# Outer products, states and query products laid out as head, value, key in a retention and mixture-of-experts layer

**Profile.** The page is one execution under the profiler, slowest core; times in us unless marked ns, Lnnn a source line. Parts: engine busy times, 40 slices in busy tenths (PEclk is TensorE's granted clock), DMA queues, the critical chain, the costliest instruction groups (busy, mean ns, idle before and its releaser), DMA issues.

```text
span 71.7 us, 1192 instructions; the slowest of 8 cores (69.1 to 71.7 us)
## 1 busy us (share of the span) xinstructions
PE 57.5 (80%) x332; PEld 45.5 (63%) x332; DVE 42.1 (59%) x122; ACT 39.2 (55%) x131; POOL 36.9 (52%) x59
## 2 busy tenths in 40 slices
PE   0150699968999609999599999999999999999900
PEld 0110688514782305899499988878888877879900
DVE  0040289979999999689989658651800223134350
ACT  5220003769951784465778888642836637838540
POOL 3040004699999936975101459565196465766100
PEclk9999999999999995599999999999999999999999
DMA  0867999950000000000000000000000000000012
GB/s 1 222 82 223 258 321 317 308 162 21 0 0 0 0 0 5 0 5 9 0 0 0 0 0 0 0 0 0 9 5 0 0 0 0 0 0 9 21 53 73
DMA packets 2214, 3.77 MB, mean 53 GB/s; under 512 B 512, under 2 KB 1536, under 8 KB 2208
## 3 DMA queue, kind: packets, MB, share of 16 engines
q1 hardware_dynamic: 2208, 3.70, 18.0%
HBM read 3.43 MB, written 0.26 MB: 52 GB/s over the span
## 4 chain that ended last, share of the span: by engine, by line
PE 52%; DVE 23%; DMA 8%; issue 6%; ACT 4%; POOL 2%; SPq 2%; DVEq 0%; ACTq 0%; POOLq 0%
DMA wv_in<-in_wv 8%; PE bank_a L565 7%; PE bank_c L552 7%; PE bank_s L565 6%; PE bank_u L497 3%; DVE qs L793 3%; PE bank_u L498 3%; PE bank_u L499 3%; DVE ret_f L821 3%; DVE ret L800 3%; ACT y_sq L666 3%; PE bank_g L497 2%; PE bank_s L457 2%; PE bank_y L497 2%; DVE qk L773 2%
## 5 line engine op out<-in xcount | busy, mean ns | idle before, releaser
L699 ACT ACTIVATE cbc<-bank_c 128x256 f32<-128x256 f32 x16 | 6.2, 385 | 7.8 <-PE bank_c L552 7.4
L944 DVE TENSOR_TENSOR hid<-bank_u,part 128x256 f32<-128x256 f32 x8 | 3.4, 425 | 11.2 <-POOL part L1064 7.6
L723 POOL TENSOR_TENSOR kv<-qk,v 128x512 f32<-128x512 f32 x6 | 6.7, 1142 | 6.2 <-ACT v L601 6.2
L457 PE MATMUL bank_s<-kv,mask 128*128 128x512 f32 x16 | 9.1, 680 | 0.9 <-POOL kv L723 0.9
L1064 POOL TENSOR_TENSOR part<-sil,cbc 128x256 f32<-128x256 f32 x8 | 5.8, 729 | 4.8 <-ACT cbc L699 4.8
L565 PE MATMUL bank_a<-d_centred,hid 128*128 128x128 f32 x36 | 6.9, 291 | 0.0
L1064 POOL TENSOR_TENSOR hid<-part,cbc 128x256 f32<-128x256 f32 x8 | 5.8, 732 | 2.1 <-ACT cbc L699 2.1
L552 PE MATMUL bank_c<-comb_t,sel 32*128 32x256 f32 x16 | 6.1, 379 | 0.0
L497 PE MATMUL bank_u<-xm_hi,w_up 128*128 128x256 f32 x18 | 5.9, 328 | 0.0
L457 PEld LDWEIGHTS bank_s<-kv,mask 128*128 128x128 f32 x16 | 2.8, 214 | 4.6 <-POOL kv L723 2.4
L565 PE MATMUL bank_s<-d_centred,hid 128*128 128x128 f32 x36 | 5.7, 286 | 0.0
(11 more groups left out here) (171 smaller groups left out, 161.4 us busy)
## 6 DMA issues: line engine op xcount, KB each, us to landing
d_in<-in_downs SPq DMA_DIRECT2D x1, 640.0 KB, 8.4
g_in<-in_gates SPq DMA_DIRECT2D x1, 584.0 KB, 10.3
u_in<-in_ups SPq DMA_DIRECT2D x1, 576.0 KB, 11.7
rot<-in_rotation SPq DMA_DIRECT2D x1, 512.0 KB, 6.3
x<-in_x SPq DMA_DIRECT2D x2, 128.0 KB, 2.8
x<-in_x SPq DMA_DIRECT2D x1, 256.0 KB, 6.6
result<-x SPq DMA_DIRECT2D x2, 128.0 KB, 1.7
w_in<-in_qk SPq DMA_DIRECT2D x1, 192.0 KB, 2.6
```

Of the source, the lines that this page charges most:

```text
L457: m = mm(bank_state[h][:, :], before, kv[b][r][h][:, :], start=(r == 0), stop=(r == R - 1))
L699: activate(cbc[j][:, :], bank_c[:, 0:N], Copy).then_inc(sems["cbc_done"], 1)
L723: return engine.tensor_tensor(kv[b][r][h][:, :].rearrange("p (h u v) -> p h u v", u=DH, v=DH), k.unsqueeze(3).broadcast_to([P, HH, DH, DH] ...
L944: tt(dst[:, :], bank_up[(b * UNITS + n) % 2][:, 0:N], other[:, :], ALU.mult).then_inc(up_used(b, n)[0], 1)
```

**Starting point.**

- median of 3 runs: 72.48 us (71.95 to 72.86)
- profiled execution: span 71.7 us on the slowest core; cores 69.1 to 71.7 us
- TensorE matmuls: 57.5 us busy, 80%
- VectorE: 42.1 us busy, 59%
- ScalarE: 39.2 us busy, 55%
- GpSimd: 36.9 us busy, 52%
- mean granted clock of TensorE: 0.974 on the slowest core, 0.970 to 0.998 on the others

**Reference program.**

```python
b, s, d = x.shape                       # 16, 256, 128
h, dh, _ = WQ.shape                     # 16 heads of 8
Q = jnp.einsum('bsd,hud->bshu', x, WQ)
K = jnp.einsum('bsd,hud->bshu', x, WK)
V = jnp.einsum('bsd,hud->bshu', x, WV)
Q = xpos_rotate(Q)
K = xpos_rotate(K)
QK = jnp.einsum('bihd,bjhd->bhij', Q, K)
scale = 1.0 - 2.0 ** (-5.0 - jnp.arange(h, dtype=jnp.float32))
D = decay_mask(s, scale)                # scale ** (i - j) for i >= j, else 0
R = jnp.einsum('bhij,bjhd->bihd', QK * D[None], V)
R = group_norm(R.reshape(b, s, d), gamma, beta, h)
y = R @ WO
```

**Patch.** kv, the states in PSUM and qs are laid out as (head, value, key) instead of (head, key, value). So the elements over which the key sum goes stand side by side for `reduce`, and eight elements (32 bytes) apart for the matmuls of `reduce_pe`, where each matmul read runs of eight before. `apply` becomes one instruction for each r, two in place of one. In `outer` the operand repeated along the innermost dimension is the value in place of the key.

```diff
@@ reduce_pe
-                terms = qs[b][h][:, :, :].rearrange("p r (n u v) -> p r n u v", u=DH, v=DH)
-                dst = sum_bank(b, h).rearrange("p (r n v) -> p r n v", r=R, v=DH)
+                terms = qs[b][h][:, :, :].rearrange("p r (m u) -> p r m u", u=DH)
+                dst = sum_bank(b, h).rearrange("p (r m) -> p r m", r=R)
                 for u in range(DH):
-                    m = mm(dst, ident[:, :], terms[:, :, :, u, :], start=(u == 0), stop=(u == DH - 1))
+                    m = mm(dst, ident[:, :], terms[:, :, :, u], start=(u == 0), stop=(u == DH - 1))
@@ outer
-                kv[b][r][h][:, :].rearrange("p (h u v) -> p h u v", u=DH, v=DH),
-                k.unsqueeze(3).broadcast_to([P, HH, DH, DH]), values.unsqueeze(2).broadcast_to([P, HH, DH, DH]), ALU.mult)
+                kv[b][r][h][:, :].rearrange("p (h v u) -> p h v u", u=DH, v=DH),
+                k.unsqueeze(2).broadcast_to([P, HH, DH, DH]), values.unsqueeze(3).broadcast_to([P, HH, DH, DH]), ALU.mult)
@@ apply
-                tt(qs[b][h][:, :, :].rearrange("p r (n v) -> p r n v", v=DH),
-                   heads(bank_state[h][:, :]).unsqueeze(1).broadcast_to([P, R, HH * DH, DH]),
-                   qk[b][:, :, half(h)].unsqueeze(3).broadcast_to([P, R, HH * DH, DH]), ALU.mult).then_inc(sems["qs_done"], 1)
+                for r in range(R):
+                    i = tt(qs[b][h][:, r, :].rearrange("p (n v u) -> p n v u", v=DH, u=DH),
+                           bank_state[h][:, :].rearrange("p (n v u) -> p n v u", v=DH, u=DH),
+                           heads(qk[b][:, r, half(h)]).unsqueeze(2).broadcast_to([P, HH, DH, DH]), ALU.mult)
+                i.then_inc(sems["qs_done"], 1)
@@ reduce
-                nc.vector.tensor_reduce(ret[b][:, h, :, :].rearrange("p r (n v) -> p (r n) v", v=DH),
-                                        qs[b][h][:, :, :].rearrange("p r (n u v) -> p (r n) v u", u=DH, v=DH),
+                nc.vector.tensor_reduce(ret[b][:, h, :, :].rearrange("p r m -> p (r m)"),
+                                        qs[b][h][:, :, :].rearrange("p r (m u) -> p (r m) u", u=DH),
                                         AX, ALU.add).then_inc(summed(b, h)[0], 1)
```

**Estimate beforehand.** Sequence 0's way to its experts was taken to bound the kernel: VectorE's sum and group norm, then TensorE's transposes. 72.5 - 0.1 (VectorE) + 0.8 (TensorE) = 73.2 us, range 71.8 to 74.4; about 72.3 if the strided read doesn't slow TensorE.

**Outcome.** New time over old: 1.011, so slower.

The changed kernel takes 73.17 us (median of 4 runs, 73.06 to 73.54) beside 72.44 us before (71.95 to 72.86). The ratio is 1.011, 95% interval 1.006 to 1.016: slower by about 0.7 us, clear of the noise, and within 2%. The profiled execution took 73.19 us, its slowest core has a span of 71.1 us, and the cores lie at 70.1 to 71.1 us.

What follows compares the result with a forecast made beforehand.

Steps and rivals of the forecast that it cites:

- A shift ahead of 37 us reaches the end: Sequence 0's way to its experts: TensorE is full after 37 us, so a shift there reaches the end.
- VectorE's key sum falls from 2.0 to about 1.2 us: VectorE's key sum of 1024 elements: side by side, about 1.2 us in place of 2.02, 0.8 less, twice.
- TensorE takes over the slow read: In reduce_pe: if the strided read limits TensorE, held somewhat likelier than not, 3.9 us in place of 2.1.
- Little of the gain on VectorE reaches the end, 0.1 to 0.2 us: VectorE behind its key sums: waits for GpSimd's operations take most of the gain, leaving 0.1 to 0.2 us.
- The split apply adds 0.07 us four times: VectorE's apply, split in two instructions: adds perhaps 0.07 us, four times.
- TensorE's slower sums cost 0.8 us at the end, all of it from sequence 1, while sequence 0's pays for itself by the clock: reduce_pe: sequence 0 delays add_near about 0.7 us, but prefix may fall from 1.92 to 1.2; sequence 1 0.6 to 1.0 late.
- A way to 74.3 us: Sequence 0's late sum on TensorE: the full 1.8 us is paid behind it and the clock still falls, giving 74.3 us.

**Why the prediction came out near, and where its sum was wrong.**

The main cause of the measured 0.7 us is two costs of about equal size. The first: applying the queries to the states in two VectorE instructions in place of one, four more in all, cost 0.3 us outside the span of any core. Device time minus longest span is 2.10 to 2.12 us in every kernel with 126 VectorE instructions, in either layout, and 1.79 to 1.82 us with 122 or 120. The second: TensorE's matmuls, which now read elements 32 bytes apart, cost 0.3 us within the span. With this read alone the longest span averaged 71.35 us in place of 71.03, and the kernel was slower by 0.5% (1.0046, 1.0012 to 1.0081). With only VectorE's and GpSimd's side changed the longest span was 71.08 us, 0.05 more, and the ratio 1.0068 (1.0027 to 1.0110). So 0.3, 0.3 and 0.05 us make the 0.7; the two ratios add up to the measured 1.011 too, each uncertain by 0.004.

Point by point:

- *A shift ahead of 37 us reaches the end.* Right. Measured from VectorE's first operation of the rotation of queries and keys, on cores whose TensorE clock didn't fall, the first transpose of the expert input came after 24.2 to 24.3 us before and after 25.3 to 25.4 with the change, 1.1 us later, and the end after 60.9 to 61.2 and 62.0 to 62.1 us, 0.9 later (one core of the changed kernel was 0.3 us behind the others at the first point and 0.2 at the second).
- *VectorE's key sum falls from 2.0 to about 1.2 us.* Right as measured, 2019 to 1214 ns, but the working behind it leaves a term out. At the rate of the short sum, 0.54 us for 384 elements, 1024 would take 1.45 us. The two sums in order, 384 and 1024 elements, fit 1.05 ns an element and a fixed 0.14 us; only with that fixed part does the forecast come out, and its 1.8 ns an element for the strided read too, which is 2.0 ns without.
- *TensorE takes over the slow read.* Right, and in size: its two sums went from 2.05 and 2.23 us to about 3.9 us each. The starts of the 16 passes are 0.23 us apart, before 0.11, which is 1.8 ns for each of the 128 columns, against VectorE's 2.02 us / 1024 = 2.0 ns an element at the same step of 32 bytes. The Trainium skill, "SBUF — State Buffer", section "Door 1: The DMA port swizzle", says that consecutive accesses to one 16-byte line run at full bandwidth and that each access to a new line pays. The traces agree on both engines: at 32 bytes every element is on a new line. The change took that read from VectorE and gave it to TensorE.
- *Little of the gain on VectorE reaches the end, 0.1 to 0.2 us.* Right for sequence 0 up to its group norm: with TensorE's read put back, the second half of the dots product lasted 1.62 us beside a GpSimd operation, in place of 0.28, and the group norm started 0.2 us earlier for 0.8 us gained. Over the whole kernel the faster sums were worth more, but the next point spent it: with the split alone the mean span of all cores grew by 0.5 us (70.82 beside 70.32), with split and faster sums it was where it had been (70.17 beside 70.20).
- *The split apply adds 0.07 us four times.* This is the step that failed. The instructions themselves cost little more (two of 683 ns, overlapping to 1.28 us, for one of 1213 ns), but behind them VectorE stood idle for 0.45 us with its data ready, and the device time grew by 0.3 us outside the span. Splitting alone made the old kernel slower by 0.8% (1.0083, 1.0043 to 1.0122).
- *TensorE's slower sums cost 0.8 us at the end, all of it from sequence 1, while sequence 0's pays for itself by the clock.* The mechanism was right, the sizes were not: together they measured 0.3 us on the slowest core. From the first rotation to the end, every core of the old kernel with this read took 61.9 to 62.1 us. Without it, four cores that kept the clock took 60.9 to 61.2 us and four that lost it 62.0 to 62.1. So the read costs 0.9 us on a core that kept its clock, 0.4 from sequence 1 and the rest from the late group norm of sequence 0, and nothing on one that had lost it, since the longer sum keeps TensorE from idling 2.3 us ahead of the group norm's transposes and the clock no longer falls behind it. The slowest of eight had a low mean clock in 21 of 23 runs of the kernel before, so it had paid most of this already; that the 0.3 us left come of all eight cores being that long now, and not some, is argued and not shown. Seven matmuls on zeros in that gap, in the old kernel, made it faster by 1.0% (0.990, 0.987 to 0.994).
- *A way to 74.3 us.* It needed the clock to fall still, behind the late sum. It didn't: the mean clock was 0.989 or more on every core in all four runs of the changed kernel.

So the prediction's 73.2 us beside the measured 73.17 is in part luck: its TensorE term was too large by 0.5 us, its gain of 0.1 us on VectorE did not show in the longest span, and the 0.3 us that the four instructions cost outside the span were missing. These errors nearly cancel.

What stays open is the mechanism behind the four instructions. That the time outside the span went with their number (120 and 122 on one side, 126 on the other) is shown; whether a boundary in the program text is crossed, and whether the idle 0.45 us is the same thing at another place, is not. The Trainium skill, "Runtime: NRT & Kernel Launch", section "Instruction fetch mechanics", says that an engine fetches its program in blocks of 16 KiB while it runs, and calls the cost of crossing a boundary mostly hidden. The profile lists an instruction queue with 3 packets and 0.05 MB before and after, which agrees with the size of the blocks, and a second one with 3 packets and 0.02 MB. The idle time stood ahead of VectorE's 46th operation in all five kernels with the split, which would fit a boundary at a fixed place of its program that the split moved out from under the 2.0 us key sum; but no run here moved it, and none placed the boundary.

**What to carry to other kernels.**

When a layout is turned so that one engine reads in order, look up every other reader of the same tile: here the engine that gained 0.8 us a sum had its gain spent on waits and on an idle time behind its split instructions, and the one that lost 1.7 to 1.9 us a sum was on the path. Compare the device time with the longest span for both kernels before explaining a difference from the timeline alone, as part of the loss can lie outside it. And where an idle gap of TensorE stands ahead of its work on the path, filling it with matmuls on zeros is a change of its own, here worth 1.0%.

**What the runs showed of the hardware that was not expected.**

Eight VectorE instructions of 0.68 us in place of four of 1.21 us cost 0.3 us outside the profiled span, and taking six short ones out elsewhere gave it back (2.11 to 1.82 us). Behind the split, VectorE idled 0.36 to 0.46 us between two reciprocals and the operation that reads them, on every core of the five kernels with the split and on none of the three without it. An idle time of TensorE of 1.45 us or less let its clock stay at the high level (2.4 GHz, granted 1.0) during the next prefix, on all 32 cores profiled with it. After 2.30 us in the kernel before, the clock was at the low level (1.2 GHz) on four cores of eight, where that prefix took 1.91 or 1.92 us in place of 1.02, and stayed high on the four others: the same idle time was followed by either.
